# Nine tiles of a CIN recommender tower: rows 16, 7 x 32, 16 become 8, 24, 7 x 32

## The diff under test

The tiles get 8, 24 and seven times 32 rows in place of 16, seven times 32, and 16. The number of tiles stays nine, and so does the order of work. Gathers per tile go from 5, 7 x 10, 5 to 3, 8, 7 x 10. The tile of 24 rows uses 120 of 128 partitions in a gather, so the host fills the array of ids with zeros first. The last tile, and with it the second part of the top layers (`TOP_PARTS`), has 32 rows in place of 16.

```diff
-TILE_ROWS = (FULL_ROWS // 2,) + (FULL_ROWS,) * (ROWS // FULL_ROWS - 1) + (FULL_ROWS // 2,)
+TILE_ROWS = (FULL_ROWS // 4, FULL_ROWS * 3 // 4) + (FULL_ROWS,) * (ROWS // FULL_ROWS - 1)
 TILES = len(TILE_ROWS)
 LAST = TILES - 1
 FIRST_ROW = [sum(TILE_ROWS[:j]) for j in range(TILES + 1)]
...
-    ids_and_starts = np.empty((CORES, P, 2, FIRST_GATHER[TILES]), np.int32)
+    ids_and_starts = np.zeros((CORES, P, 2, FIRST_GATHER[TILES]), np.int32)
...
-        ids_and_starts[:, :, 0, at] = of_tile.reshape(CORES, P, GATHERS[j])
+        used = GATHER_FIELDS[j] * TILE_ROWS[j]
+        ids_and_starts[:, :used, 0, at] = of_tile.reshape(CORES, used, GATHERS[j])
         of_tile = np.broadcast_to(starts[places].T[None, :, None, :], of_tile.shape)
-        ids_and_starts[:, :, 1, at] = of_tile.reshape(CORES, P, GATHERS[j])
+        ids_and_starts[:, :used, 1, at] = of_tile.reshape(CORES, used, GATHERS[j])
```

## What the kernel has to compute

```python
e = jnp.stack([tbl_f[ids[:, f]] for f in range(39)], axis=1)   # 39 tables, 16 wide
h = e                                                           # a compressed interaction network
for i, S in enumerate([128, 128, 128]):
    Fk = h.shape[1]                                             # 39, 64, 64
    Wr = Ws[i].reshape(39, Fk, S)
    out = relu(einsum('bfd,bgd,fgs->bsd', e, h, Wr) + bs[i][None, :, None])
    h, direct = (out[:, :64], out[:, 64:]) if i != 2 else (None, out)
    outs.append(direct)
z = sum(concatenate(outs, axis=1), axis=-1)                     # 256 per row
h = concatenate([z, dense_ctx], axis=1)                         # 272
h = maximum(h @ W_top1 + b_top1, 0.0)                           # 512
h = maximum(h @ W_top2 + b_top2, 0.0)                           # 256
y = h @ W_top3
```

## Baseline

| | |
|---|---|
| time, median of 3 runs | 370.95 us (370.28 to 374.43) |
| the profiled execution's own time | 369.83 us |
| its span on the slowest core | 368.3 us (cores 362.1 to 368.3) |
| TensorE busy | 320.2 us (87%) |
| VectorE busy | 283.9 us (77%) |
| GpSimd busy | 259.6 us (70%) |
| ScalarE busy | 243.8 us (66%) |
| chain of waits, by engine | TensorE 68%, ScalarE 16%, issue 6%, another core or unknown 3%, DMA 3% |

### Profiler output for the unedited kernel

How to read it: one execution, slowest core, us unless ns; L and a number is a source line. 1 busy time by engine, 2 the same in 40 slices (tenths; PEclk the granted TensorE clock), 3 DMA queues, 4 the chain that set the end, 5 groups by cost and what they waited for, 6 DMA issues and landing times.

```text
span 368.3 us, 4948 instructions; the slowest of 8 cores (362.1 to 368.3 us)
## 1 busy us (share of the span) xinstructions
PE 320.2 (87%) x1201; PEld 214.8 (58%) x1201; DVE 283.9 (77%) x299; ACT 243.8 (66%) x368; POOL 259.6 (70%) x181
## 2 busy tenths in 40 slices
PE   0055099989999999999999999999999999799997
PEld 0043086756556655665566566656665666459686
DVE  1321199799799989998999899999989995985610
ACT  0520466974997499749975997599659965972911
POOL 4777038989799979997999798776856583754320
PEclk9995559999999999999999999999999999899997
DMA  7746289699679669945695839283922420000000
GB/s 200 198 92 124 80 195 223 111 186 190 103 189 210 117 142 198 216 83 135 140 193 82 181 75 205 47 189 74 214 40 78 85 58 2 0 1 3 0 0 2
DMA packets 22945, 42.89 MB, mean 116 GB/s; under 512 B 15445, under 2 KB 17710, under 8 KB 20818
## 3 DMA queue, kind: packets, MB, share of 16 engines
q1 hardware_dynamic: 17590, 38.29, 48.6%
q10 hardware_dynamic: 2767, 3.62, 3.4%
q0 software_dynamic: 2560, 0.66, 2.8%
HBM read 41.89 MB, written 0.97 MB: 116 GB/s over the span
## 4 chain that ended last, share of the span: by engine, by line
PE 68%; ACT 16%; issue 6%; another core or an unknown queue 3%; DMA 3%; DVE 2%; ACTq 1%; POOL 0%; DVEq 0%; POOLq 0%
PE bank L663 28%; PE bank L652 25%; PE bank L640 12%; ACT bank L783 9%; ACT z_hi_pool L762 5%; DMA embedding_rows<-in_tables,table_row 2%; DVE z_pool L572 2%; PE bank L699 2%; ACT w_hi L797 1%; PE bank L686 1%; DMA ids_and_starts<-in_ids_and_starts 1%; ACTq L396 1%; ACT direct L773 1%; ACT z_hi_own L762 1%
## 5 line engine op out<-in xcount | busy, mean ns | idle before, releaser
L372 POOL TENSOR_TENSOR z_lo_pool<-z_pool,z_hi_pool 128x1024 fp32r<-128x1024 f32 (+4 forms) x96 | 182.1, 1903 | 60.0 <-ACT z_hi_pool L762 51.2
L663 PE MATMUL bank<-z_full,w_full 128*128 128x512 f32 (+6 forms) x318 | 133.2, 555 | 0.0
L762 ACT ACTIVATE z_hi_pool<-z_pool 128x1024 fp32r<-128x1024 f32 (+4 forms) x98 | 82.6, 860 | 54.2 <-DVE z_pool L572 47.8
L783 ACT ACTIVATE bank<-bank,b 32x512 f32<-32x512 f32 (+1 forms) x144 | 85.9, 597 | 37.5 <-remote 18.8
L572 DVE TENSOR_TENSOR z_pool<-x_wide,bank 128x1024 f32<-128x1024 f32 (+2 forms) x90 | 83.7, 954 | 19.7 <-ACT bank L783 19.6
L409 POOL DMA_INDIRECT embedding_rows<-in_tables,table_row x80 | 76.9, 961 | 30.1 <-DVE z_lo_pool L372 14.3
L663 PEld LDWEIGHTS bank<-z_full,w_full 128*128 128x128 f32 (+3 forms) x318 | 60.6, 193 | 45.2 <-issue 40.3
L652 PE MATMUL bank<-z_hi_pool,w_hi 128*128 128x512 f32 (+5 forms) x169 | 72.1, 431 | 8.2 <-ACT z_hi_pool L762 7.6
L572 DVE TENSOR_TENSOR z_full<-x_wide,bank 128x1536 f32<-128x1536 f32 (+5 forms) x45 | 70.7, 1571 | 0.7 <-PE bank L663 0.7
L652 PE MATMUL bank<-z_hi_pool,w_lo 128*128 128x512 f32 (+5 forms) x169 | 62.7, 375 | 0.0
L640 PE MATMUL bank<-z_lo_pool,w_hi 128*128 128x512 f32 (+5 forms) x169 | 60.8, 428 | 0.3 <-POOL z_lo_pool L372 0.3
(11 more groups left out here) (38 smaller groups left out, 156.2 us busy)
## 6 DMA issues: line engine op xcount, KB each, us to landing
x_wide<-x_rows SPq DMA_DIRECT2D x28, 640.0 KB
x_pairs<-x_rows SPq DMA_DIRECT2D x21, 390.0 KB
x_pairs<-x_rows SPq DMA_DIRECT2D x21, 156.0 KB
top<-in_W ACTq DMA_DIRECT2D x2, 1280.0 KB
x_base<-x_rows SPq DMA_DIRECT2D x21, 78.0 KB
embedding_rows<-in_tables,table_row POOLq DMA_INDIRECT x80
x_wide<-x_rows SPq DMA_DIRECT2D x4, 320.0 KB
x_pairs<-x_rows SPq DMA_DIRECT2D x6, 195.0 KB
```

The lines of the kernel that those rows point to most:

```text
L372: eng.tensor_tensor(lo[r], z_of(kind, n)[r, m, cols], hi[r].bitcast(F32), ALU.subtract).then_inc(lo_made[kind], 1)
L663: ins = nc.tensor.matmul(acc[:, cols], w_of, z_full[r, n % FULL_RING, c - c0, cols], start=(c == 0), stop=(final and c == c1 - 1))
L762: nc.scalar.activation(z_hi[kind][r, n % HI_RING[kind], m, 0:COLS[j]], z_of(kind, n)[r, m, 0:COLS[j]], ACT.Copy).then_inc(hi_made[kind], 1)
L783: nc.scalar.activation(h[q * QUARTER:(q + 1) * QUARTER, cols], acc[src, cols], ACT.Relu, bias=bias[src, :]).then_inc(done, 1)
```

## A guess before measuring

The prediction took a chain, then TensorE, to bound the kernel where the change acts. It summed -3 - 9 + 10.7 - 4.5 + 3 + 1.5 to about -1.5, took -2.5 us, and forecast 368.5 us, range 362.5 to 374.

## Measured

Change in run time: +0.9%.

The kernel with 8, 24 and seven times 32 rows takes 374.79 us (374.39 at the lowest), the kernel before beside it 372.39: a ratio of 1.009, 95% interval [1.0064, 1.0115]. It is slower by 0.9%, where 368.5 was forecast, with a range of 362.5 to 374. Some executions ran with the cores of one die at a lower granted clock (408.12 us once after the change), and the comparisons here leave them out. The profiled executions have spans of 368.3 us before and 373.1 us after, 4.8 us more, on core 1 in both.

What follows compares the result with a forecast made beforehand.

Steps and rivals of the forecast that it cites:

- the stretch shrinks with VectorE's work: From the first tile's layer 1 to 76.15 us: stretches of 15.00 and 17.29 us become 23.5 in sum, 9 off.
- The start: Before the first tile's layer 1: two gathers fewer at about 1.2 us each and smaller loads, about 3 us off.
- a still earlier start: At TensorE's start: it could come earlier than counted, so -2.5 us was taken for the sum of about -1.5.
- The rows that come back: In the full stretch on TensorE: 8 rows more of layers 1 and 2, 16 more of layer 0, 10.7 us on.
- The tail: End of the kernel, last tile full instead of half: -4.5 us, +3 us, and 1 to 2 us more.
- -4.5 for layer 0 hidden badly: Near the end: the half tile's layer 0 was too short to hide ScalarE's finish of tile 7; about 4.5 us off.
- +3 for the last finish: Last tile's finish, hidden only by the first top layer: 512 columns, 0.64 us a step for 0.45, 3 us on.
- +1.5 for the clock: At the end: a clock falling in the last finish's gap, and the last reduces, cost 1 to 2 us more.
- The way to the other side that was named: Small loads cost as much to issue, losing the 3 us; last tile's layer 2 at half clock adds 4; about 375 us.

## Afterwards

### Why the prediction was wrong

**The main cause.** TensorE runs layer 1 of a tile, then layer 0 of the next tile, then the first one's layer 2. The change takes 8 rows out of the first tile, but on the core that sets the time the stretch from the first tile's layer 1 to the second tile's stays nearly as long, 27.73 us before and 26.76 after; on the other three cores of its die 27.5 to 28.3 us become 24.2 to 24.7. Counting the earlier start too, TensorE reaches the second tile's layer 1 8.4 us sooner on the slowest core (74.36 to 65.92 us). The rows that were taken out come back behind that point: 8 rows of layers 1 and 2 and 16 of layer 0, at the steady rate 7.5 + 3.2 = 10.7 us. What is left to do from there takes 13.2 us more (293.94 us before, 307.18 after), so the span grows by 4.8 us; over the runs the ratio is 1.009.

**The step that failed: the stretch shrinks with VectorE's work.** The prediction took the two stretches of the start, from VectorE's first product of layer 1 at 43.86 us up to 76 us, from 32.3 to 23.5 us, because VectorE was busy in nearly all of them; that was 9 off. VectorE's busy time did fall, from 24.79 to 16.50 us. But on the core that sets the time the stretch lost 1.0 us from TensorE's first matmul on, and 1.6 us from VectorE's first product on (43.86 to 74.36 us before, 37.03 to 65.92 after). Two other limits stood there, of about the same length:

- TensorE was busy 25.95 us of it before and 25.59 after. Its matmuls of 128 columns begin 0.11 us after one another at full rate, those of 256 columns 0.12 us, so a tile of 8 rows costs it most of what one of 16 does (6.6 us for layer 2, and 7.8 in a run that streamed 256 columns for the same 8 rows); and it ran layer 1 of that tile at a spacing of 0.21 us, half the rate, and came out of the half rate only at 59.3 us, 20 us after the start of layer 1, where the kernel before came out of it at 53.7, after 7. The Trainium skill, page "TensorE: Matmul & The Clock Gate", section "LDWEIGHTS (loading the stationary operand)", gives a weight load as its columns divided by 1.2, in ns, whatever its rows: for 128 columns about 107 ns as an estimate from that page. At full rate the trace agrees, with a spacing of 0.11 us where a matmul streams only 128 columns; at half rate the spacing is 0.21 us, twice that, and there the measurement decides.
- The loads of the second tile and the chain behind them: with a short first tile, VectorE waits 3.82 us for the second tile's `x_pairs` (the operand of that tile's layer 0, which SyncE loads), to 51.10 us, where it waited for no DMA on that core before. Behind it come the second tile's layer 0, ScalarE's finish, VectorE's product and ScalarE's rounding, before layer 1 can begin.

How the two share the stretch shows from core to core:

- The half rate holds the kernel after. The two cores that waited 0.59 us or not at all for `x_pairs` still took 24.58 and 24.24 us, with TensorE at half rate through layer 1 and into the next layer 0; a third waited 3.62 us and took 24.73, so the loads added little there. The core that sets the time ran at half rate some 2 us longer than these (20 us from the start of layer 1, 18 at most on the others), and took 26.76. With extra matmuls ahead of the 8-row tile, the two cores that waited 1.57 us or not at all had the full rate back when the next layer 0 began, and took 22.57 and 22.64 us.
- The loads hold where the rate is eased. With 256 columns in each matmul of the 8-row tile, half of them copies, the full rate came back by 44.8 us on the slowest core, and the kernel took 374.25 us. On the two cores of the slower die where VectorE waited 2.99 and 3.77 us for `x_pairs`, the stretch took 25.54 and 24.36 us; on the two that waited for none, 22.69 and 21.70, and these cores were 2 to 5 us shorter in all (369.1 and 367.7 us for 372.5 and 371.5). With most of the 8-row tile's matmuls left out, TensorE was busy only 18.04 us of the stretch on the slowest core, which waited 3.94 us for `x_pairs`, and it still took 26.64 us; on a core without a wait it took 21.38.

I had first held the half rate alone to be the cause; for the core that sets the time, the run with 256 columns refuted that. Even where neither limit held in full, the stretch took 21.4 to 22.7 us for 27.5 before: 5 to 6 us less, where 9 were forecast.

**The size of the first tile by itself.** Tiles of 8, seven times 32 and 24 rows reached the second tile's layer 1 only 2.3 us before the kernel with 16 first on the slowest core (72.04 and 74.36 us), and took 379.94 us, 2.0% over the kernel before. Tiles of 16, 16 and seven times 32 reached it at 66.92 us, 1.0 us after the tiles of 8 and 24, and took 372.13 us, the time of the kernel before within the noise: with the same last tile, the split into 8 and 24 took 2.7 us more than the split into 16 and 16, with intervals that just touch.

**The start: right in kind, too small.** Three microseconds were forecast for fewer gathers and smaller loads, and one more was taken off in the end for a still earlier start (the terms themselves add up to -1.3, not -1.5); layer 1 of the first tile began 7.5 us earlier (46.63 to 39.16). A part of it is the second tile's: with the same first tile of 16 rows and a second one of 16 it began at 41.08 us.

**The rows that come back: right.** The 10.7 us for them were a term of the sum, and the six full tiles, 218.87 and 218.74 us, keep the steady rate that it was priced at.

**The tail: two terms right, one too small.** The sum had -4.5 for layer 0 hidden badly, +3 for the last finish and +1.5 for the clock, 0 in all. The tail is 58.26 us before, with 33.2 us of TensorE's work at the steady rate, and 41.62 us after, with 15.0: what is beyond the work goes from about 25.0 to 26.6, 1.6 us worse. The gap for the last finish, between the last tile's layer 1 and its layer 2, grew by 3.1 us beyond TensorE's work, as forecast. The last tile's layer 2 and the reduces and top layers behind it took 3.0 us more beyond their work, for the 1.5 of the clock; layer 2 ran at half rate from about 342 to 346 us. The rest of the miss, about 1 us, lies between 65.92 and 112.74 us, where the tile of 24 rows runs.

**The way to the other side that was named.** It had the start not coming earlier and the last tile's layer 2 beginning at half rate, for 375 us. The second came, for some 4 us; the first did not, as layer 1 began 7.5 us earlier and it was the stretch behind it that didn't shorten. That the time is near 375 is luck.

**What stays open.** No kernel had both limits eased on all four cores of the slower die. The cores that had them eased ended at about the same time as in the kernel before (with 256 columns two of them took 369.1 and 367.7 us, and in six executions of the kernel before beside it the same two took 365.8 to 370.3 and 366.0 to 371.0), so a gain in the whole is not shown. Not shown either is why `x_pairs` come some 4 us later on two of the four cores, why the rate falls in the tile of 8 rows and in that of 24, and why the cores of one die reach layer 1 later than those of the other.

### What to carry to other kernels

A smaller first tile pays only as far as every engine's time and the next tile's loads shrink with it; look for the width below which an engine's instruction stops getting shorter (here matmuls of 128 columns are spaced 0.11 us, those of 256 columns 0.12). What is cut from the first tile comes back at the steady rate, so compare that price (here 7.5 us for 8 rows of two layers) with what the next tile's start really gains (2.3 us on the slowest core). An engine that is busy in nearly all of a stretch isn't its only limit: before scaling by it, add up the others there too, and look at every core that could set the time: here two of four waited for loads and two did not.

### What the hardware showed

- A matmul of rounded products (`z_hi`) with 128 columns and a new 128-column weight load each time is spaced 0.11 us at full rate, one of 256 columns 0.12 us, and at half rate both 0.21 us.
- In layer 1 of the 8-row tile TensorE fell back to half its rate even where extra matmuls ran up to that tile: with them the granted clock on one core was 0.92 from 18 to 39 us and 0.50, 1.2 GHz, from 47 to 53.
- In the kernel after, the clock column shows 1.00 for that stretch while the spacing is 0.21 us up to 50.8 us. With the extra matmuls one core shows 0.50 from 39 to 47 us at the same spacing, so 0.21 us is the half rate, and the spacing is the better witness. The Trainium skill, page "TensorE: Matmul & The Clock Gate", section "Seeing it yourself", warns that the clock's trace events can be unreliable on trn2; the 1.00 here agrees.
